# Two lists of element writes on GpSimd: from straight line to loops over fetched records

**Trace summary.** One profiled execution on the slowest core, in us unless ns is written; L12 is line 12 of the kernel. 1 busy time (PEld: TensorE's weight loads), 2 busy tenths in 40 slices (PEclk: granted clock), 3 DMA queues, 4 the chain that ended last, 5 costly groups with the idle time before them and its releaser, 6 DMA issues.

```text
span 5710.1 us, 74745 instructions
## 1 busy us (share of the span) xinstructions
PE 3552.4 (62%) x25853; PEld 3338.7 (58%) x25854; DVE 3018.3 (53%) x4121; ACT 1590.3 (28%) x2251; POOL 2974.8 (52%) x2764
## 2 busy tenths in 40 slices
PE   0925000009999999645555554156379999699797
PEld 0614000009999999534444444155369889699797
DVE  8736000004454544477777777877854344544445
ACT  0000000005545455201111111033255345455455
POOL 0477777778777787777777777056300000030400
PEclk9955555559999999855555555589789999899998
DMA  9990000018858588033333333055258358588685
GB/s 374 413 394 21 0 0 0 0 29 272 267 165 272 169 270 257 24 92 96 97 96 97 92 99 92 26 147 176 82 186 264 115 172 272 163 280 268 225 266 164
DMA packets 550522, 927.57 MB, mean 162 GB/s; under 512 B 98804, under 2 KB 340042, under 8 KB 537591
## 3 DMA queue, kind: packets, MB, share of 16 engines
q1 hardware_dynamic: 454850, 698.30, 38.7%
q10 hardware_dynamic: 14260, 162.21, 6.9%
q0 software_dynamic: 81152, 63.62, 4.8%
HBM read 692.09 MB, written 231.77 MB: 162 GB/s over the span
## 4 chain that ended last, share of the span: by engine, by line
POOL 44%; PE 25%; issue 15%; DVE 8%; ACTq 3%; DMA 2%; ACT 2%; DVEq 1%; POOLq 0%; SPq 0%
PE banks L792 20%; POOL cells_b L539 16%; POOL cells L522 14%; POOL work L547 13%; ACTq L627 3%; PE banks L865 2%; PE banks L727 2%; DVE big L1377 1%; ACT banks L662 1%; DVE V L1140 1%; DMA cells<-work 1%; DVE Z L1163 1%; ACT X L582 1%; DMA work<-gathered 0%; PE banks L714 0%
## 5 line engine op out<-in xcount | busy, mean ns | idle before, releaser
L792 PE MATMUL banks<-rows,wides 128*128 128x256 f32 x17150 | 2094.7, 284 | 842.0 <-ACT wides L607 768.9
L792 PEld LDWEIGHTS banks<-rows,wides 128*128 128x128 f32 x17150 | 2073.0, 193 | 863.3 <-issue 767.2
L1131 DVE CAST wides<-big 128x768 fp32r<-128x768 f16 (+1 forms) x1380 | 811.5, 592 | 1848.0 <-PE banks L792 1111.6
L607 ACT CAST wides<-big 128x768 fp32r<-128x768 f16 x1380 | 1147.8, 833 | 1662.7 <-PE banks L792 918.5
L539 POOL DMA_INDIRECT cells_b<-queue_i x784 | 907.5, 1158 | 241.0 <-issue 238.6
L547 POOL DMA_INDIRECT work<-tab,stage x832 | 884.4, 1063 | 253.5 <-issue 251.7
L522 POOL DMA_INDIRECT cells<-big x784 | 797.4, 1017 | 299.6 <-issue 238.6
L564 POOL DMA_INDIRECT V<-tab,nodei x100 | 116.1, 1161 | 1221.4 <-DMA tab<-X 915.5
L831 PE MATMUL banks<-ident,work 128*128 128x128 f32 x832 | 193.9, 410 | 466.1 <-DVE work L1240 466.1
L837 PE MATMUL banks<-V,work 128*128 x1664 | 385.3, 425 | 133.3 <-ACT work L656 133.3
L837 PEld LDWEIGHTS banks<-V,work 128*128 128x128 f32 x1664 | 357.8, 326 | 173.1 <-issue 173.1
(11 more groups left out here) (299 smaller groups left out, 3367.6 us busy)
## 6 DMA issues: line engine op xcount, KB each, us to landing
big<-cells SPq DMA_DIRECT2D x490, 416.0 KB, 4.0
big<-cells SPq DMA_DIRECT2D x490, 384.0 KB, 3.8
big<-cells_b SPq DMA_DIRECT2D x300, 384.0 KB, 3.8
cells_b<-work ACTq DMA_DIRECT2D x50, 1600.0 KB
cells<-work ACTq DMA_DIRECT2D x49, 1600.0 KB, 42.4
gathered<-work SPq DMA_DIRECT2D x104, 512.0 KB, 3.6
work<-gathered SPq DMA_DIRECT2D x104, 512.0 KB, 4.3
big<-cells_b SPq DMA_DIRECT2D x100, 416.0 KB, 4.5
```

What stands on the lines that cost most here:

```text
L607: act.copy(wides[:, 2 * m % QUEUE, 0:SPLIT * P], halves[:, m % HALVES, 0:SPLIT * P]).then_inc(s_widea, 1)
L792: last = pe.matmul(banks[:, j % 8, i % 2 * 256:i % 2 * 256 + 256], wides[:, q % QUEUE, at * P:(at + 1) * P], rows2[:, s, :], start=(s == 0 ...
L1131: dve.tensor_copy(wides[:, (2 * m + 1) % QUEUE, 0:(tiles - SPLIT) * P], halves[:, m % HALVES, SPLIT * P:tiles * P]).then_inc(s_wided, 1)
```

**Timings so far.**

- median of 3 runs: 5709.26 us
- profiled execution, its own time: 5712.0 us
- its span in the profile: 5710.1 us
- GpSimd (POOL) busy: 2974.8 us, 52%
- TensorE (PE) busy: 3552.4 us, 62%
- chain that ended last: POOL 44%, PE 25%, issue 15%, DVE 8%
- first list (L522), first to last start: 234.2 to 1269.3 us
- second list (L539), first to last start: 1273.3 to 2427.1 us
- record fetches of the second list (L526): 14, from 1270.3 to 2316.6 us
- first list waiting for the zero fill: 61.0 us, once
- second list waiting for its first record: 2.4 us, once
- gathers (L547) waiting for anything but issue: 1.8 us in 6 waits, 0.3 us the longest

**Computes.**

```python
def _segment_sum(src, seg, n):
    return jax.ops.segment_sum(src, seg, n)
...
edge_index = jnp.stack([src, dst])
x = _layernorm(x + _L0_gnn_ref(x, edge_index, ...))   # 3 x: segment_sum(h[src] * norm, dst) + b
x = _layernorm(x + _L1_gnn_ref(x, edge_index, edge_weight, ...))  # softmax over the edges of a node
x = _layernorm(x + _L2_gnn_ref(x, edge_index, ...))   # 2 x: mean of x[src] by dst
x = _layernorm(x + _L3_gnn_ref(x, edge_index, ...))   # 2 x: mean of x[col] by row
```

**Modification.** Both lists use one helper. VectorE lays addresses and counts out in SBUF as records of 14 addresses and 14 counts (21 words); SyncE copies both lists of records to HBM; GpSimd fetches a record into one of two buffers and issues its 14 writes. An iteration holds two records; the first and last iteration of each list stand outside the loop. A record is fetched in the middle of the one before it, once the writes of the record before that have landed. The first list, which read the large SBUF tile directly and waited for landings 28 columns at a time, now goes the same way.

```diff
-LANDING = 4
-BATCHED = 28
-LATER = 56
+PIECE = 14
+RECORD = PIECE + PIECE // 2
...
-            sp.dma_start(later[:, :, 0:LATER], cell_b.rearrange("p (b n) -> p b n", n=LATER)).then_inc(s_kept, 16)
-            sp.dma_start(later[:, :, LATER:LATER + LATER // 2], count16.bitcast(I32).rearrange("p (b n) -> p b n", n=LATER // 2)).then_inc(s_kept, 16)
+            for k in range(2):
+                sp.dma_start(listed[k].rearrange("(p b) n -> p (b n)", p=P), records[k]).then_inc(s_kept, 16)
...
-            pool.wait_ge(s_go, go("cells"))
+            def fetch(k, j, at):
+                pool.dma_start(queue_i[:, j, :], listed[k][at, :]).then_inc(s_queue[k][j], 16)
+
+            def scatter(k, to, i, first=False, last=False):
+                for j in range(2):
+                    pool.wait_ge(s_queue[k][j], i * 16 + 16)
+                    pool.sem_inc(s_pass, 1)
+                    for u in range(PIECE):
+                        if u == PIECE // 2 and not (last and j == 1):
+                            if j == 1 or not first:
+                                pool.wait_ge(s_scat[k][1 - j], (i + j) * (16 * PIECE))
+                                pool.sem_inc(s_pass, 1)
+                            fetch(k, 1 - j, bass.ds(i * (2 * P) + (j + 1) * P, P))
+                        pool.indirect_dma_start(to[:, :], bass.IndirectOffsetOnAxis(ap=queue_i[:, j, u:u + 1].bitcast(U32), axis=0),
+                                                queue_i[:, j, PIECE:RECORD].bitcast(H16)[:, u:u + 1], None).then_inc(s_scat[k][j], 16)
+
+            def scatters(k, to):
+                fetch(k, 0, slice(0, P))
+                scatter(k, to, 0, first=True)
+                with pool.Fori(1, PIECES // 2 - 1) as i:
+                    scatter(k, to, i)
+                scatter(k, to, PIECES // 2 - 1, last=True)
+
+            pool.wait_ge(s_kept, 32)
             pool.wait_ge(s_zero, 16 * TILES)
-            for c in range(COLS):
-                b = c // BATCHED
-                if c % BATCHED == 0 and b >= 2:
-                    pool.wait_ge(s_scat[(b - 2) % LANDING], 16 * BATCHED * ((b - 2) // LANDING + 1))
-                pool.indirect_dma_start(cells[:, :], bass.IndirectOffsetOnAxis(ap=cell_i[:, c:c + 1].bitcast(U32), axis=0),
-                                        count16[:, c:c + 1], None).then_inc(s_scat[b % LANDING], 16)
-
-            def fetch(b):
-                pool.dma_start(queue_i[:, b % 2, :], later[:, b, :]).then_inc(s_queue[b % 2], 16)
-
-            pool.wait_ge(s_kept, 32)
+            scatters(0, cells)
+            for j in range(2):
+                pool.wait_ge(s_scat[0][j], SETTLED)
             pool.wait_ge(s_zero_b, 16 * CT)
-            fetch(0)
-            for c in range(COLS):
-                b, u = c // LATER, c % LATER
-                if u == 0:
-                    pool.wait_ge(s_queue[b % 2], 16 * (b // 2 + 1))
-                if u == LATER // 2 and b + 1 < COLS // LATER:
-                    if b:
-                        pool.wait_ge(s_scat_b[(b - 1) % 2], 16 * LATER * ((b - 1) // 2 + 1))
-                    fetch(b + 1)
-                pool.indirect_dma_start(cells_b[:, :], ...
+            scatters(1, cells_b)
```

More of the change, by code:

```diff
@@ L56, in build @@
     STEPS = COLS // U
+    PIECES = COLS // PIECE
     HALF = COLS // 2
@@ L60, in build @@
     assert D == P and CH2 == COLS and CH2 >= CHUNKS and N + P - 1 <= NC and COLS <= WIDTH and STEPS % 2 == 0
-    assert ROWQ * 256 == NC and DUMP % 256 == 0 and NPAD < 8191 and NC <= 8192 and COLS <= 2048 and COLS % (BATCHED * LANDING) == 0
-    assert sum(SWEEPS) == CT and sum(BACKS) == TILES and COLS % LATER == 0
+    assert ROWQ * 256 == NC and DUMP % 256 == 0 and NPAD < 8191 and NC <= 8192 and COLS <= 2048
+    assert sum(SWEEPS) == CT and sum(BACKS) == TILES and COLS % (2 * PIECE) == 0
     ctx = ExitStack()
@@ L85, in build @@
         cells_b = dram("cells_b", (DUMP + CT * P * NC, 1), H16)
-        later = dram("later", (P, COLS // LATER, LATER + LATER // 2), I32)
+        listed = [dram(f"listed{k}", (P * PIECES, RECORD), I32) for k in range(2)]
         adj_b = cells_b[DUMP:DUMP + CT * P * NC, :].rearrange("(n c) o -> n (c o)", c=NC)
@@ L117, in build @@
         identr = sb("identr", [P, P], R32)
-        queue_i = sb("queue_i", [P, 2, LATER + LATER // 2], I32)
+        queue_i = sb("queue_i", [P, 2, RECORD], I32)
         idxA = sb("idxA", [P, VP], I32)
@@ L165, in build @@
         s_zero = sem("s_zero")
-        s_scat = [sem(f"s_scat{j}") for j in range(LANDING)]
+        s_scat = [[sem(f"s_scat{k}_{j}") for j in range(2)] for k in range(2)]
         s_half = [sem(f"s_half{j}") for j in range(HALVES)]
@@ L177, in build @@
         s_kept = sem("s_kept")
-        s_queue = [sem(f"s_queue{j}") for j in range(2)]
-        s_scat_b = [sem(f"s_scat_b{j}") for j in range(2)]
+        s_queue = [[sem(f"s_queue{k}_{j}") for j in range(2)] for k in range(2)]
         s_soh = sem("s_soh")
@@ L220, in build @@
         w_row = big[:, TW + 3 * COLS:TW + 4 * COLS]
[L221 to L224, removed]
+        records = [bigi[:, TW + 4 * COLS + k * PIECES * RECORD:TW + 4 * COLS + (k + 1) * PIECES * RECORD] for k in range(2)]
+        cell_i, cell_b = [a.rearrange("p (b n) -> p b n", n=RECORD)[:, :, 0:PIECE] for a in records]
+        assert TW + 4 * COLS + 2 * PIECES * RECORD <= HALFAT
+        dump_i = bigi[:, HALFAT:HALFAT + COLS]
+        pieces = lambda a: a.rearrange("p (b n) -> p b n", n=PIECE)
         none16 = work[:, 2048:2048 + NC // 2].bitcast(H16)
@@ L375, in build @@
         CONSTS = 16
-        SETTLED_B = 16 * COLS // 2
-        SETTLED = 16 * COLS // LANDING
+        SETTLED = 16 * COLS // 2
         ADD0 = 4 * U
@@ L422, in _ @@
                     sp.dma_start(row[:, g * P:(g + 1) * P], tvT[g:g + 1, :]).then_inc(s_tv, 16)
-            for j in range(LANDING):
-                sp.wait_ge(s_scat[j], SETTLED)
+            for j in range(2):
+                sp.wait_ge(s_scat[0][j], SETTLED)
             def dense_strips(k, first=0, last=None):
@@ L470, in _ @@
             for j in range(2):
-                sp.wait_ge(s_scat_b[j], SETTLED_B)
+                sp.wait_ge(s_scat[1][j], SETTLED)
             for r, (name, buf) in enumerate((("x3", X), ("h3", Z))):
@@ L525, in fetch @@
-            def fetch(b):
-                pool.dma_start(queue_i[:, b % 2, :], later[:, b, :]).then_inc(s_queue[b % 2], 16)
-            pool.wait_ge(s_kept, 32)
-            pool.wait_ge(s_zero_b, 16 * CT)
-            fetch(0)
-            for c in range(COLS):
-                b, u = c // LATER, c % LATER
-                if u == 0:
-                    pool.wait_ge(s_queue[b % 2], 16 * (b // 2 + 1))
-                if u == LATER // 2 and b + 1 < COLS // LATER:
-                    if b:
-                        pool.wait_ge(s_scat_b[(b - 1) % 2], 16 * LATER * ((b - 1) // 2 + 1))
-                    fetch(b + 1)
-                pool.indirect_dma_start(cells_b[:, :], bass.IndirectOffsetOnAxis(ap=queue_i[:, b % 2, u:u + 1].bitcast(U32), axis=0),
-                                        queue_i[:, b % 2, LATER:LATER + LATER // 2].bitcast(H16)[:, u:u + 1], None).then_inc(s_scat_b[b % 2], 16)
+            def fetch(k, j, at):
+                pool.dma_start(queue_i[:, j, :], listed[k][at, :]).then_inc(s_queue[k][j], 16)
@@ new lines, in scatters @@
+            def scatters(k, to):
[5 more added lines that the diff above has]
+            pool.wait_ge(s_kept, 32)
+            pool.wait_ge(s_zero, 16 * TILES)
+            scatters(0, cells)
+            for j in range(2):
+                pool.wait_ge(s_scat[0][j], SETTLED)
+            pool.wait_ge(s_zero_b, 16 * CT)
@@ L999, in _ @@
             link(dve.tensor_tensor_scan(alike[:, 0:COLS][:, ::-1], same[:, 1:COLS + 1][:, ::-1], onesw[:, 0:COLS], 0.0, ALU.mult, ALU.add))
-            link(dve.tensor_copy(count16, alike[:, 0:COLS]))
+            for a in records:
+                counts = a.bitcast(H16).rearrange("p (b n) -> p b n", n=2 * RECORD)[:, :, 2 * PIECE:2 * RECORD]
+                link(dve.tensor_copy(counts[:, :, 0:PIECE], pieces(alike[:, 0:COLS])))
             link(dve.tensor_scalar(part_i, in_order, 8191, None, ALU.bitwise_and))
@@ L1012, in _ @@
             link(dve.tensor_scalar(part_i, part_i, 255, None, ALU.bitwise_and))
-            link(dve.tensor_tensor(cell_i, slo_i, part_i, ALU.bitwise_or))
-            link(dve.copy_predicated(cell_i, same[:, 0:COLS].bitcast(I32), dump_i))
+            link(dve.tensor_tensor(cell_i, pieces(slo_i), pieces(part_i), ALU.bitwise_or))
+            link(dve.copy_predicated(cell_i, pieces(same[:, 0:COLS].bitcast(I32)), pieces(dump_i)))
             row_b, tail_b = Vi[:, 5248:5248 + COLS], tzi[6]
@@ L1026, in _ @@
             link(dve.tensor_scalar(tail_b, in_order, 255, None, ALU.bitwise_and))
-            link(dve.tensor_tensor(cell_b, row_b, tail_b, ALU.bitwise_or))
-            link(dve.copy_predicated(cell_b, same[:, 0:COLS].bitcast(I32), dump_i))
```

(2 more changed lines are left out.)

**After the run.** The kernel now needs 1.0% more time.

| | before | after |
|---|---|---|
| median | 5709.6 us (8 runs, 5702.29 to 5718.55) | 5763.68 us (7 runs, 5761.61 to 5781.75) |
| ratio, 95% interval | | 1.0103 [1.0088, 1.0117] |
| span of the profiled execution | 5710.1 us | 5768.2 us |
| list one, first to last start | 234.2 to 1269.3 us (1035.1) | 240.0 to 1304.5 us (1064.5) |
| list two, first to last start | 1273.3 to 2427.1 us (1153.8) | 1312.8 to 2486.6 us (1173.8) |

The change costs 54 us between the medians, 0.95%. The ratio of 1.0103 stands for 59 us and its interval for 50 to 67 us; the spans of the two profiled executions differ by 58 us.

The account below looks back on a forecast made before the run. GpSimd's unbroken row of indirect DMAs, list one, list two, then gathers, was taken to bound the kernel; 83 us of fetches, 3 of start and 2 of settling gave 5709 + 88 = 5797 us, predicted as 5795 us, range 5765 to 5840.

Parts of the forecast that it names:

- GpSimd bounds the kernel up to the end of the gathers: From 234 to about 3570 us GpSimd runs one unbroken row of indirect DMAs; additions to either list move the end one for one.
- A loop makes a write neither cheaper nor dearer: Writes of both lists: straight-line 1.017 or 1.158 us, looped gathers 1.063 us, same 0.30 us gap; no saving expected.
- The rival that the prediction priced at 5650 us: List two's writes fall from 1.158 to 0.97 us as loops end instruction fetching against DMA traffic, 147 us; faster: chance 0.07.
- The price of a write follows the DMA share: GpSimd's indirect DMAs: busy time per instruction 0.97 us at share 0.02, 1.07 at 0.35, 1.15 at 0.67.
- three stretches: Stretches at DMA share 0.02, 0.35 (inside the gather loop) and 0.67 (straight line), with 0.97, 1.07 and 1.15 us each.
- the quiet stretch: The stretch at DMA share 0.02, where busy time divided by count is 0.97 us.
- 98 fetches at 0.85 us, 83 us: Both lists: 98 more record fetches on GpSimd, each taken as 0.85 us with an address from the loop register, 83 us.
- Starts, 3 + 2 = 5 us: Starting list one by a fetch adds about 3 us, the settling between the lists 2 us.
- the 2 us for settling: Between list one and list two: settling adds 2 us.
- The wait before each fetch is free: Before each record fetch: it asks for writes at least seven back, some 9 us, against landings of a few microseconds.

**Why the prediction was right in direction and too high in size.**

The main cause of the slowdown is the issuing of 98 more record fetches by GpSimd, which is the engine that the span follows up to the end of the gathers: its fetches took 9.2 us in all before (14 of them) and 69.4 us after (112), 60.2 us more, and the kernel became 54 us slower between the medians and 58 us in the profiled executions.

**GpSimd bounds the kernel up to the end of the gathers, so what is added to the lists comes out one for one: right.** Everything added to the lists, 59.5 us by the starts, showed as a first gather 59.6 us later and a span 58.1 us longer. With the same loops over records of 56 columns (28 fetches) the first gather came 48.3 us earlier than with 112, and the time was 5723 us.

**A loop makes a write neither cheaper nor dearer: right.** With the loops written out as straight-line code the kernel took 5760.7 us against 5763.7, and a write of the second list 1148 ns in both. The rival that the prediction priced at 5650 us, straight-line code paying for instruction fetches under DMA traffic, would have shown as dearer writes in that kernel. A write of the second list did fall from 1158 ns to 1148 ns, and all writes together by 10.3 us, but the straight-line version shows it as well, so the loop isn't its cause.

**The price of a write follows the DMA share: wrong, as the trace of the kernel before already shows.** The prediction read this from three stretches and used it to judge whether a loop would save anything. In two short stretches of the first list, both at a DMA share of 1.01, the prices differ (columns: time, PE, PEld, DVE, ACT and POOL busy with counts, clock, DMA share, GB/s):

```profile
240.00:300.00 60.00, 59.71 (x306) 42.14 (x304) 46.69 (x109) 0.00 (x0) 48.12 (x40) 1.00 1.01 398
330.00:350.00 20.00, 0.00 (x0) 0.00 (x0) 0.00 (x0) 0.00 (x0) 15.12 (x17) 0.50 1.01 392
```

With VectorE (DVE) busy for 46.69 of 60 us a write costs 1.20 us; with VectorE idle every write of the timeline takes 0.96 or 0.97 us, the price of the quiet stretch, whatever the DMAs move. The second list agrees: its 64 writes that no VectorE instruction overlaps take 0.97 us in the mean and 1.01 at most, also the 39 beside a matmul and the 15 beside ScalarE; the other 720 take 1.17 us. So what makes a write dearer goes with VectorE's instructions; no run changed these alone. It cost the forecast nothing, since no saving was forecast from it.

**98 fetches at 0.85 us, 83 us: the step that was mis-sized.** They measured 60.2 us, 0.61 us each. The prediction took 0.595 us, the median, as 0.69 us with a gap, and added 0.16 us for an address from a loop register. That addition was a guess beyond the rows, and it is not paid: the sequencer's arithmetic, 57 and 29 ns, first appears at 290.2 us for a fetch that starts at 294.63 us, ahead of the instruction and beside running writes. The gap is not paid either: a fetch starts the moment the write before it ends, and the 0.30 us behind it belongs to the next write. The fetches' own busy time was the whole price, and the kernel before already had its mean, 9.2 us over 14 or 659 ns.

The Trainium skill, "Perfetto Trace Analysis", section "DMA Instruction — SWDGE (GPSIMD)", says that the bar of a DMA issued by GpSimd ends when its descriptors are made, not when the data has moved. The trace agrees: the fetches' bars are 0.58 us at the median and their landings come 1.8 to 7.7 us after the start.

**Starts, 3 + 2 = 5 us: too small.** The first write of list one came 5.8 us later, waiting 6.3 us for its record, since under the zero fill a fetch lands in 6.0 to 7.7 us. The step between the lists grew from 4.0 to 8.3 us: the 2 us for settling measured 1.7, but the first record of list two then took 5.1 us of waiting where it had taken 2.4. Together 10.1 us. That the writes became 10.3 us cheaper and cancelled it is luck: the prediction had no such term, and no run here shows its cause.

**The wait before each fetch is free: right.** Only between the lists did GpSimd wait for landings, 1.7 us. A wait that the prediction didn't name, behind the fetch, lies not far off: the record was always there after 7 writes of lead, some 9 us, against landings of up to 7.7 us. With records of 8 columns, 4 writes of lead, records came up to 2.2 us late while the second zero fill ran, and that kernel took 5846.9 us: 49.7 us of added fetching, 23.1 us of new idle time in list one and 5.6 us between the lists.

With the fetches of the first list moved to SyncE, the kernel took 5739.5 us: 32.7 us of fetching left GpSimd and the first write came 6 us earlier, but list one gained 13.2 us of idle time: six gaps 112 writes apart, one of 6.53 us and five of 1.7 us, each of which lasts until the write before it has landed. Why GpSimd is held there stays open.

The sum was therefore 5709 + 60 + 10 - 10 = 5769 us, where the profiled execution took 5769.9 us. The forecast was 5795 us with a range of 5765 to 5840; the median of 5763.7 us is 1.3 us below its lower end, and the ratio of 1.0103 on 5709 us gives 5768 us, 3 us inside.

**What to carry to other kernels.**

On an engine that issues DMAs back to back and bounds the span, count issues. A small DMA costs its mean issue time, whatever its bytes: a fetch of 48, 84 or 336 bytes a partition held GpSimd for 0.61, 0.62 and 0.62 us. So fetch records as large as the buffer allows (56 columns in place of 14 gave 41 us back), or let an idle queue fetch them and look for the idle time that this may bring. Take that price from the mean busy time of the same instruction in the profile, and add no gap or address arithmetic until a timeline shows that the engine stands still for it. The Trainium skill, "DMA: Bandwidth & Descriptors", section "SWDGE vs HWDGE vs iDMA", states that GpSimd makes the descriptors of its DMAs in software while SyncE's are made by hardware. No run here can show how they are made. What one shows is the price: GpSimd's fetch time fell by 32.7 us once SyncE issued half of the fetches, and 24 us of the kernel's time came back with it.

Before a price is put down to one cause, look for a stretch in which that cause acts alone: 20 us with the DMAs busy and VectorE idle were enough to show that a write's price does not follow the DMA share.

**What the runs showed of the hardware.**

- A fetch's landing goes by the stretch: 6.0 to 7.7 us while the second zero fill runs (DMA share 0.97), 1.8 to 2.1 us in the quiet rest of list one (0.02), 3.7 us at the median beside the dense passes, for 84 bytes a partition as for 336. The first record of a list kept GpSimd waiting 6.3 and 5.1 us.
- An element write takes 0.96 or 0.97 us with VectorE idle, at a DMA share of 1.01 as at 0.02; with VectorE busy for 46.69 of 60 us it takes 1.20 us.
- With GpSimd only writing in list one and SyncE fetching, GpSimd stands still every 112 writes until the last write has landed, 6.5 us under the zero fill and 1.7 us (every 144 us) later. Such gaps are in none of the lists in which GpSimd waits for landings itself, nor in the gathers, where it doesn't. No run here explains them.
